# Loading x in 4 KB runs by quarters, ordering its nodes at the PSUM read, and moving the reads of the sums to other blocks

## The chip, the cores and the metric

The kernel runs on one core of one Trainium2 chip. The metric is the device time of one execution in microseconds, as the median of several runs. Lower is better.

## The reference, cut to what matters

x is 4096 x 128, adj is a 4096 x 4096 matrix of zeros and ones. Two graph layers follow each other, each with a residual sum and a layer norm.

```python
def L0(h, adj, W, a):                      # graph attention, H = 4 heads of FH = 32
    hp = (h @ W).reshape(n, H, FH)
    s, d = einsum('nhf,hf->hn', hp, a[:, :FH]), einsum('nhf,hf->hn', hp, a[:, FH:])
    e = leaky_relu(s[:, :, None] + d[:, None, :], 0.2)
    attn = softmax(where(adj > 0, e, -inf), axis=2)
    return elu(einsum('hij,jhf->ihf', attn, hp))
def conv(x, adj, eps, W, b):               # three layers
    h = adj @ x + (1 + eps) * (adj @ x)
    for i in range(3): h = relu(h @ W[i].T + b[i])
    return h
x = layernorm(x + L0(x, adj, W, a))
x = layernorm(x + concat(conv(x, adj, ..1), conv(x2, adj, ..2)) @ Wm.T + bm)
```

## The kernel before, in words

**Engines and order.** One block with hand-written programs for SyncE (SP, only DMA queues), GpSimd (POOL), TensorE (PE), ScalarE (ACT) and VectorE (DVE). Every order is written out by hand; the engines meet at semaphores.

**Chunks and blocks.** The 4096 nodes are NC = 8 chunks of 512. A chunk is K = 4 tiles of 128. In SBUF a node has the order "b c w k": partition b*32+w, chunk c, tile k. The attention runs over the 8 chunks n of target nodes, and inside each over the 8 blocks c of source nodes. PE's work for a block is 32 matmuls with the mask itself (L630, the "rows") and 64 matmuls with compared and masked heads (L623, the "heads"). In the last block of a chunk the two are mixed tile by tile, so that the four tiles of sums are finished one after the other.

**Who feeds PE.** For a block, ACT makes 9 of the 16 steps of comparison (`greater`, L882) and DVE the other 7 (`compare_block`, L1254). DVE then masks the block (`mask_group`, L1246), which releases the heads of the block. The blocks lie in a ring of RING = 4 places, so compare work of block c waits until PE has used block c-4.

**The sums.** At the end of a chunk its sums lie in the 8 PSUM banks. ACT reads one half of each tile (`evacuate`, L945), DVE the other half (`evacuate` and `evacuate_tile`, L1210), and then DVE turns a part of it (L1216). PE may write tile t of the next chunk only when both halves of tile t have been read (the waits on `act_evac` and `dve_evac` in `attend`, L706 to L708). When the last is read, POOL combines the sums (`combine`, L308 to L534) and adds them to the rows of x that lie in the tile `xs`. Where ACT and DVE do their reads of chunk n-1 is fixed in their programs: in chunk n, ahead of a certain block (`evac_at` on ACT, `c == 2` on DVE).

**The opening.** SP loads w and a, then x in eight DMAs (L363): two halves of the chunks, each in four blocks of 32 partitions, in runs of 2 KB. PE warms itself with WARM_OPENING = 22 matmuls of the identity (L586), waits for the first half of x, turns its 4 groups (L556) into four PSUM banks, projects three groups (L578), turns the second half, projects the rest. ACT (L855) and DVE (L1112) copy the turned groups from PSUM into `xT`, ACT (L861) and DVE (L1120, L1121, L1123) read the projections. Then PE makes the s rows (L601). POOL waits for the first half of x before it issues the first chunk of adj (L493, conversion to 8 bits in the DMA). Behind the opening DVE turns the four tiles of adj's first chunk (`turn`, L1147), SP loads a quarter of x2 behind each turned tile (L404), and x2 is split in two parts (ACT L915 and L919, DVE L1194) before PE can use it (L640). SP later stores turned masks (L392) and reads the s rows back (L374).

**The second layer** (L747, L729, L737, L805) is not touched by the diff.

## Time and profile before

| what | value |
| --- | --- |
| median of 3 runs | 713.16 us (711.66 to 714.66) |
| the profiled execution's own time | 714.43 us |
| its span, first to last instruction | 712.6 us |
| mean granted TensorE clock | 0.983 |
| PE busy | 681.0 us, 96% |
| DVE busy, ACT busy, POOL busy | 529.8, 517.0, 213.6 us |
| matmul lines L623, L630, L747 | 260.7, 236.4, 74.4 us |
| DMA moved | 61.73 MB |

The first thing to see in it is that PE is busy nearly all the time, and that the chain that ended last runs over PE for two thirds of the span. DVE and ACT are about three quarters busy over all, but nearly fully busy in the attention. Times in the trace are microseconds from the first instruction.

### The profile page before, as it was taken

Reading aid. Unit: us, or ns where it says so; the run is one execution under the profiler, and the core shown is the slowest. Engines: PE = TensorE matmul, PEld = TensorE weight load, DVE = VectorE, ACT = ScalarE, POOL = GpSimd, SP = SyncE. Lnnn points to the kernel's source line nnn. Section 1 sums busy time; section 2 is a strip of 40 time slices with the busy share of each in tenths; the row PEclk is TensorE's granted clock in tenths of the full one; section 3 lists DMA queues with packets and bytes.
Section 4 is the critical chain, followed back from the end, with each engine's and each line's share of the span. In section 5 each row is a group of like instructions: output and inputs, shape, how many; then the busy total and the mean of one; then the engine's idle time right before and its main releaser. Section 6 shows DMA issues by size and latency. Waiting matters only on the chain.

```text
span 712.6 us, 17307 instructions
## 1 busy us (share of the span) xinstructions
PE 681.0 (96%) x7263; PEld 563.1 (79%) x7263; DVE 529.8 (74%) x898; ACT 517.0 (73%) x737; POOL 213.6 (30%) x237
## 2 busy tenths in 40 slices
PE   8488999997999999999999999999999999999996
PEld 7388999996999999999999999998984444444454
DVE  3898999999998999799799889979987011111013
ACT  3789999997996999899699889969832232322243
POOL 4116605585045436607524142230502000000000
PEclk9879999998999999999999999999999999999998
DMA  8949989829609805921960110001006013443101
GB/s 177 100 126 235 106 77 233 81 18 234 62 1 225 88 2 180 108 27 50 197 68 2 60 17 2 2 10 23 2 14 253 16 41 136 148 149 114 34 15 30
DMA packets 47659, 61.73 MB, mean 87 GB/s; under 512 B 23136, under 2 KB 41184, under 8 KB 45152
## 3 DMA queue, kind: packets, MB, share of 16 engines
q0 software_dynamic: 18432, 16.79, 25.4%
q1 hardware_dynamic: 28960, 43.80, 19.5%
q8 instruction: 57, 0.93, 0.5%
q14 instruction: 18, 0.15, 0.1%
q10 hardware_dynamic: 192, 0.07, 0.0%
HBM read 94.11 MB, written 16.84 MB: 156 GB/s over the span
## 4 chain that ended last, share of the span: by engine, by line
PE 67%; DVE 9%; issue 1%; ACT 0%; DVEq 0%; ACTq 0%
PE ps L623 23%; PE ps L630 19%; PE ps L747 14%; DVE ring L1254 6%; PE ps L729 5%; DVE ring L1246 2%; PE ps L805 2%; PE ps L737 2%; PE ps L789 1%; DVE sums L1210 0%; PE ps L783 0%; PE ps L795 0%; DVE x_turned_sums L1216 0%; ACT s_all L1057 0%; DVE stats L1237 0%
## 5 line engine op out<-in xcount | busy, mean ns | idle before, releaser
L882 ACT ACTIVATE ring<-s_all,dbig 128x512 fp8e4<-128x512 f32 x576 | 416.9, 855 | 0.0
L623 PE MATMUL ps<-parts,ring 128*128 128x132 f16 x4096 | 260.7, 221 | 3.4 <-DVE ring L1246 3.4
L623 PEld LDWEIGHTS ps<-parts,ring 128*128 128x128 fp8e4 x4096 | 253.1, 97 | 6.8 <-issue 4.9
L630 PE MATMUL ps<-parts,maskT 128*128 128x260 f16 (+1 forms) x2048 | 236.4, 272 | 5.2 <-DVE sums L1210 4.0
L1254 DVE TENSOR_SCALAR ring<-s_all,dneg 128x512 uint8<-128x512 f32 x448 | 229.6, 608 | 0.1
L630 PEld LDWEIGHTS ps<-parts,maskT 128*128 128x128 fp8e4 x2048 | 193.3, 98 | 30.0 <-issue 5.7
L1246 DVE TENSOR_TENSOR ring<-ring,maskT 128x2048 int32<-128x2048 int32 x64 | 148.9, 2328 | 2.2 <-ACT ring L882 1.7
L493 POOL DMA_DIRECT2D mask<-in_adj_dram x128 | 83.2, 671 | 66.6 <-ACT uw L935 26.8
L1446 DVE TENSOR_TENSOR sums<-ps,xs 128x512 f32<-128x512 f32 x7 | 4.8, 691 | 117.8 <-PE ps L737 117.8
L747 PE MATMUL ps<-maskT,mask 128*128 128x512 fp8e4 x320 | 74.4, 387 | 0.0
L747 PEld LDWEIGHTS ps<-maskT,mask 128*128 128x128 f16 x320 | 30.6, 96 | 43.5 <-issue 5.1
L1011 ACT ACTIVATE s_all<-ps,bias 128x512 f32<-128x512 f32 x36 | 24.7, 687 | 47.9 <-PE ps L729 47.9
L308 POOL TENSOR_TENSOR sums<-sums 128x264 f32<-128x264 f32 x29 | 21.7, 778 | 96.2 <-DVE sums L1210 86.5
L331 POOL TENSOR_TENSOR sums<-sums,rden 128x512 f32<-128x512 f32 (+1 forms) x8 | 7.8, 976 | 121.7 <-DVE rden L1232 121.7
L945 ACT ACTIVATE sums<-ps 128x396 f32<-128x396 f32 x32 | 15.5, 496 | 36.7 <-PE ps L623 27.2
L729 PE MATMUL ps<-s_all,wt 128*128 128x512 f32 x84 | 39.5, 593 | 0.2 <-ACT s_all L1005 0.2
L1147 DVE STREAM_TRANSPOSE maskT<-mask 128x1024 int32<-128x1024 int32 x32 | 39.2, 1226 | 0.1
L1210 DVE COPY sums<-ps 128x392 f32<-128x392 f32 x32 | 17.5, 560 | 25.8 <-PE ps L623 18.0
L747 PE MATMUL ps<-ring,mask 128*128 128x512 fp8e4 x128 | 30.9, 387 | 0.0
L1014 ACT ACTIVATE std<-moments,ln_eps 128x4 f32<-128x4 f32 x6 | 1.8, 297 | 36.9 <-DVE moments L1454 36.9
L747 PEld LDWEIGHTS ps<-ring,mask 128*128 128x128 f16 x128 | 12.3, 96 | 19.0 <-issue 5.1
L729 PEld LDWEIGHTS ps<-s_all,wt 128*128 128x128 f32 x84 | 15.7, 188 | 13.9 <-issue 8.8
(137 smaller groups left out, 414.7 us busy)
## 6 DMA issues: line engine op xcount, KB each, us to landing
mask<-in_adj_dram POOLq DMA_DIRECT2D x128, 128.0 KB, 16.5
mask_words<-maskT SPq DMA_DIRECT2D x6, 2048.0 KB, 9.0
maskT<-mask_words SPq DMA_DIRECT2D x4, 2048.0 KB, 8.6
s_all<-s_rows SPq DMA_DIRECT2D x7, 1024.0 KB, 10.9
ring<-mask_words SPq DMA_DIRECT2D x2, 2048.0 KB, 10.9
xs<-in_x_dram SPq DMA_DIRECT2D x8, 256.0 KB, 7.1
mask<-in_L_gnn_x_dram SPq DMA_DIRECT2D x16, 128.0 KB, 2.6
x_sums<-x_turned_sums SPq DMA_DIRECT2D x128, 16.0 KB, 5.6
```

Source lines behind the costliest of these rows:

```text
L308: last = eng.tensor_tensor(full[:, t, :, 0:4:2, :], full[:, t, :, 0:4:2, :], full[:, t, :, 1:4:2, :], ALU.add)
L493: pool.dma_start(mask[b * Q:(b + 1) * Q, n % 2 * K + t, :].rearrange("w (b j) -> w b j", b=NB), adj_v[n, t, b]).then_inc(adj_landed[n % 2 ...
L623: mm = pe.matmul(ps[:, bank, at:at + HB], ringf8[:, c % RING, h, t * P:(t + 1) * P, k], head_parts[:, c * K + k, h], start=h in first, sto ...
L630: return pe.matmul(ps[:, 2 * t + 1, HB:HB + width], maskTf8[:, par, c, t * P:(t + 1) * P, k], z_x2_part[:, c * K + k, r, 0:width], start=s ...
L729: pe.matmul(ps[:, 4 + q, :], wt[:, q * L + l, :], hid[:, 2 * q + l % 2, :], start=True, stop=True).then_inc(mlp_done, 1)
L747: mm = pe.matmul(ps[:, 2 * par, :], ypart[:, c, q, k, :], masks[:, c, :, k], start=(c == 0 and k == 0 and q == 0), stop=(c == NC - 1 and k ...
L882: return act.activation(ringf8[:, c % RING, h, :, k], s_all[:, par, h, :], ACT.Relu, bias=dbig[:, c * K + k, h:h + 1], scale=STEP_GAIN, sa ...
L1011: act.activation(hid[:, 2 * q + (l + 1) % 2, :], ps[:, 4 + q, :], ACT.Relu, bias=bias[:, q * L + l:q * L + l + 1]).then_inc(hid_ready, 1)
L1147: dve.transpose(maskT[:, par, :, t * P:(t + 1) * P].rearrange("p c (b i) -> p b c i", b=NB), mask[:, par * K + t, :].bitcast(I32).rearrang ...
L1210: dve.tensor_copy(sums[:, t, BANK0:ACC], ps[:, 2 * t + 1, 0:ACC - BANK0]).then_inc(dve_evac, 1)
L1246: dve.tensor_tensor(ring[:, c % RING], ring[:, c % RING], maskT[:, par, c:c + 1, :].to_broadcast([P, H, CH]), ALU.bitwise_and).then_inc(b_ ...
L1254: last = dve.tensor_scalar(ring8[:, c % RING, h, :, k], s_all[:, par, h, :], dneg[:, c * K + k, h:h + 1], MASK_BYTE, ALU.is_gt, ALU.mult)
```

## The change

1. x is loaded with node = partition*32 + r (`x_runs`), 4 KB of each of the 128 partitions in each of four DMAs, one semaphore for each quarter. w and a go out on ACT's queue.
2. PE turns two groups for each landed quarter, into all eight PSUM banks, then waits for all copies, then projects all eight groups. The copies from PSUM (`turned_x`) write with a stride of 8 elements, so that `xT` has the old order.
3. `xs` is loaded a second time in the old order, by four DMAs on SP's queue behind the first store of a mask. POOL waits for it ahead of its load of adj's chunk 3, DVE ahead of the last combination.
4. POOL waits for the second quarter (as much of x as the first half was) before it loads adj. The warming is 10 matmuls in place of 22.
5. The reads of the sums of chunk n-1 in chunk n move. DVE: n = 2 from ahead of block 2 to behind the masking of block 0, n = 3 stays ahead of block 2, n > 3 from ahead of block 2 to ahead of block 3. In chunk 2 each block is also masked right behind its comparison instead of one block later. ACT: n = 3 from (block 1, step 5) to block 2, n = 4 from block 2 to (block 2, step 4), n > 4 from block 2 to block 3.

```diff
-WARM_OPENING = 22
+WARM_OPENING = 10
+        xT_of = xT.rearrange("f (c q u l) -> f l q c u", c=NC, q=NB * K, u=NB)
+        def turned_group(g):
+            return ps[:, g, :].rearrange("p (q c u) -> p q c u", q=NB * K, u=NB)
+        x_runs = x.rearrange("(p r) f -> p r f", r=NT)
 # banks of the projections
-            return 4 + 2 * (g % 2) if g < 4 else 2 * (g % 4)
+            return 2 * (g % 4)
 # SP
-            sp.dma_start(wext[:, 0:F], w).then_inc(w_landed, 16)
-            sp.dma_start(a_all, a.partition_broadcast(P)).then_inc(w_landed, 16)
-            for half in range(2):
-                for b in (0, 2, 1, 3):
-                    sp.dma_start(xs[b * Q:(b + 1) * Q, half * NT // 2:(half + 1) * NT // 2, :] ...
+            for q in range(K):
+                sp.dma_start(xs[:, q * NC:(q + 1) * NC, :].rearrange("p r f -> p (r f)"),
+                             x_runs[:, q * NC:(q + 1) * NC, :].rearrange("p r f -> p (r f)")
+                             ).then_inc(x_landed[q], 16)
             load_s(1, 1)
             load_chunk(1, 1)
+            sp.wait_ge(xt_turned, NC)
+            for b in (0, 2, 1, 3):
+                sp.dma_start(xs[b * Q:(b + 1) * Q, :, :].rearrange("p (c k) f -> p c (k f)", k=K),
+                             x_v[b]).then_inc(x_again, 16)
 # POOL
-            pool.wait_ge(x_landed[0], 16 * NB)
+            pool.wait_ge(x_landed[1], 16)
             pool.wait_ge(uw_ready, 2)
+            pool.wait_ge(x_again, 16 * NB)
 # PE
-            pe.wait_ge(x_landed[0], 16 * NB)
-            turn_x(range(NC // 2))
+            for q in range(K):
+                pe.wait_ge(x_landed[q], 16)
+                turn_x(range(q * NC // K, (q + 1) * NC // K))
             pe.wait_ge(w_src_ready, 1)
-            project(range(3))
-            pe.wait_ge(x_landed[1], 16 * NB)
-            turn_x(range(NC // 2, NC))
-            project(range(3, NC))
+            pe.wait_ge(xt_even, NC // 2)
+            pe.wait_ge(xt_odd, NC // 2)
+            project(range(NC))
 # ACT
-                act.activation(xT[:, g * CH:(g + 1) * CH], ps[:, g % (NC // 2), :], ACT.Copy).then_inc(xt_even, 1)
+                act.activation(xT_of[:, g], turned_group(g), ACT.Copy).then_inc(xt_even, 1)
+            act.dma_start(wext[:, 0:F], w).then_inc(w_landed, 16)
+            act.dma_start(a_all, a.partition_broadcast(P)).then_inc(w_landed, 16)
-                evac_at = {1: (1, 0), 2: (1, 0), 3: (1, 5)}.get(n, (2, 0))
+                evac_at = {1: (1, 0), 2: (1, 0), 3: (2, 0), 4: (2, 4)}.get(n, (3, 0))
 # DVE
-                dve.tensor_copy(xT[:, g * CH:(g + 1) * CH], ps[:, g % (NC // 2), :]).then_inc(xt_odd, 1)
+                dve.tensor_copy(xT_of[:, g], turned_group(g)).then_inc(xt_odd, 1)
                 for c in range(NC):
-                    if c == 2:
+                    if c == (2 if n == 3 else 3) and n > 2:
                         evacuate(n - 1)
                     compare_block(n, par, c)
-                    if c > 0:
+                    if n == 2:
+                        mask_group(n, par, c)
+                    elif c > 0:
                         mask_group(n, par, c - 1)
+                    if n == 2 and c == 0:
+                        evacuate(n - 1)
-                mask_group(n, par, NC - 1)
+                if n != 2:
+                    mask_group(n, par, NC - 1)
+            dve.wait_ge(x_again, 16 * NB)
```

## Rows read from the trace of the kernel before

**Rows 1.** The page: the chain that ended last, shares of the span.

```profile
PE 67%; DVE 9%; issue 1%; ACT 0%; DVEq 0%; ACTq 0%
```

**Rows 2.** Busy time by stage: opening and chunk 0, then chunks 1, 2, 5, 7.

```profile
core 0: us, PE busy (x) PEld busy (x) DVE busy (x) ACT busy (x) POOL busy (x), PEclk, DMA share, GB/s
0.00:107.00 107.00, 89.09 (x1081) 84.24 (x1081) 90.40 (x158) 87.44 (x114) 35.61 (x56) 0.94 0.90 137
107.00:170.70 63.70, 59.69 (x773) 55.99 (x771) 61.98 (x90) 57.43 (x86) 38.76 (x45) 0.99 0.78 134
170.70:232.70 62.00, 62.00 (x768) 57.27 (x769) 57.34 (x81) 53.81 (x77) 25.04 (x29) 0.95 0.62 110
352.60:412.60 60.00, 59.45 (x771) 55.88 (x769) 54.66 (x79) 54.38 (x77) 17.43 (x13) 1.00 0.32 45
```

**Rows 3.** In order of time, boundary of chunks 1 and 2; idle before in brackets.

```profile
160.47 6.52 DVE L1254 TENSOR_SCALAR ring<-s_all,dneg 128x512 uint8<-128x512 f32 x14
166.90 2.27 DVE L1246 TENSOR_TENSOR ring<-ring,maskT 128x2048 int32<-128x2048 int32 x1
169.88 1.96 DVE L1210 COPY sums<-ps 128x392 f32<-128x392 f32 x4
170.68 6.46 PE L630 MATMUL ps<-parts,maskT 128*128 128x260 f16 x32 [4.01 <-DVE sums L1210]
171.99 2.85 POOL L308 TENSOR_TENSOR sums<-sums 128x264 f32<-128x264 f32 x4 [8.05 <-DVE sums L1210]
172.58 7.81 DVE L1254 TENSOR_SCALAR ring<-s_all,dneg 128x512 uint8<-128x512 f32 x7
180.85 3.71 PE L630 MATMUL ps<-parts,maskT 128*128 128x260 f16 x32
182.48 2.90 DVE L1254 TENSOR_SCALAR ring<-s_all,dneg 128x512 uint8<-128x512 f32 x7
227.42 0.50 ACT L945 ACTIVATE sums<-ps 128x396 f32<-128x396 f32 x1 [4.41 <-PE ps L623]
227.42 0.57 DVE L1210 COPY sums<-ps 128x392 f32<-128x392 f32 x1 [0.94 <-PE ps L623]
```

**Rows 4.** Stretches behind that boundary and at 66 us (columns as in rows 2).

```profile
66.00:67.00 1.00, 0.57 (x11) 0.58 (x12) 1.00 (x3) 1.00 (x2) 0.34 (x1) 1.00 1.09 101
174.00:176.00 2.00, 2.00 (x11) 1.38 (x10) 2.00 (x3) 2.00 (x4) 1.82 (x3) 0.50 1.07 159
```

**Rows 5.** In order of time, start of chunk 5: PE's wait for a masked block.

```profile
361.89 2.27 DVE L1246 TENSOR_TENSOR ring<-ring,maskT 128x2048 int32<-128x2048 int32 x1
364.31 4.03 PE L623 MATMUL ps<-parts,ring 128*128 128x132 f16 x64 [0.55 <-DVE ring L1246]
```

**Rows 6.** DVE's waits, 346 to 353 us: total, times, longest.

```profile
DVE sums L1210 <- PE ps L623: 3.8, 3, 1.3
DVE sums L1210 <- PE ps L630: 1.3, 1, 1.3
```

**Rows 7.** In order of time, the opening.

```profile
1.67 3.92 SPq L363 DMA_DIRECT2D xs<-in_x_dram  x8
10.19 1.97 PE L556 MATMUL ps<-ident,xs 128*128 128x128 f32 x16 [1.38 <-DMA xs<-in_x_dram]
18.34 3.95 PE L578 MATMUL ps<-wext,mask 128*128 128x136 f32 x32 [0.25 <-DVE mask L1112]
```

**Rows 8.** The eight loads of x: issue ns, first and last start, landing.

```profile
L363 SPq DMA_DIRECT2D xs<-in_x_dram x8: 431/432/591, 1.7 to 5.1; - x8
DMA to landing us min/median/max: 4.5/7.1/9.4
```

**Rows 9.** The page's DMA issues: KB each, us to landing.

```profile
maskT<-mask_words SPq DMA_DIRECT2D x4, 2048.0 KB, 8.6
```

**Rows 10.** In order of time, PE's wait for the split x2.

```profile
66.43 7.32 PE L640 MATMUL ps<-parts,maskT 128*128 128x128 f16 x128 [1.63 <-DVE parts L1194]
```

**Rows 11.** adj's last load of chunk 1 (issued at 59.8), and its turning.

```profile
mask<-in_adj_dram POOLq DMA_DIRECT2D x1, 128.0 KB, 24.1
105.06 1.23 DVE L1147 STREAM_TRANSPOSE maskT<-mask 128x1024 int32<-128x1024 int32 x1
```

More of the change, by code:

```diff
@@ L169, in gat_gin_resnorm_kernel @@
         s_v = s_dram.rearrange("c h k i -> (c h k) i")
-        x_landed = [sem(f"x_landed{half}") for half in range(2)]
+        x_landed = [sem(f"x_landed{q}") for q in range(K)]
+        x_again = sem("x_again")
         w_landed = sem("w_landed")
@@ L358, in _ @@
         def _(sp):
-            sp.dma_start(wext[:, 0:F], w).then_inc(w_landed, 16)
-            sp.dma_start(a_all, a.partition_broadcast(P)).then_inc(w_landed, 16)
-            for half in range(2):
-                for b in (0, 2, 1, 3):
-                    sp.dma_start(xs[b * Q:(b + 1) * Q, half * NT // 2:(half + 1) * NT // 2, :].rearrange(
-                        "p (c k) f -> p c (k f)", k=K),
-                        x_v[b, :, half * NC // 2:(half + 1) * NC // 2]).then_inc(x_landed[half], 16)
+            for q in range(K):
+                sp.dma_start(xs[:, q * NC:(q + 1) * NC, :].rearrange("p r f -> p (r f)"),
+                             x_runs[:, q * NC:(q + 1) * NC, :].rearrange("p r f -> p (r f)")
+                             ).then_inc(x_landed[q], 16)
             for l in range(L):
@@ L549, in turn_x @@
                 for g in groups:
-                    if g >= NC // 2:
-                        if g % 2 == 0:
-                            pe.wait_ge(xt_even, g // 2 - 1)
-                        else:
-                            pe.wait_ge(xt_odd, g // 2 - 1)
                     for k in range(K):
-                        last = pe.transpose(ps[:, g % (NC // 2), k * P:(k + 1) * P], xs[:, g * K + k, :], ident[:])
+                        last = pe.transpose(ps[:, g, k * P:(k + 1) * P], xs[:, g * K + k, :], ident[:])
                     last.then_inc(xt_turned, 1)
@@ L561, in project @@
                 for g in groups:
-                    if g % 2 == 0:
-                        pe.wait_ge(xt_even, g // 2 + 1)
-                    else:
-                        pe.wait_ge(xt_odd, g // 2 + 1)
-                    if 2 <= g < 4:
-                        pe.wait_ge(xw_ready, g - 1)
-                        pe.wait_ge(ds_ready, g - 1)
-                    elif 4 <= g < 6:
-                        pe.wait_ge(xt_even, 4)
-                        pe.wait_ge(xt_odd, 4)
-                    elif g >= 6:
+                    if g >= 4:
                         pe.wait_ge(xw_ready, g - 3)
@@ L864, in projected @@
                     ACT.Copy).then_inc(xw_ready, 1)
-            turned_x(0)
-            turned_x(2)
-            projected(0)
-            projected(1)
-            projected(2)
-            turned_x(4)
-            turned_x(6)
-            for g in range(3, NC):
+            act.dma_start(wext[:, 0:F], w).then_inc(w_landed, 16)
+            act.dma_start(a_all, a.partition_broadcast(P)).then_inc(w_landed, 16)
+            for g in range(0, NC, 2):
+                turned_x(g)
+            for g in range(NC):
                 projected(g)
@@ L1124, in projected @@
                                   X, ALU.max, apply_absolute_value=True).then_inc(xw_top, 1)
-            turned_x(1)
-            turned_x(3)
-            projected(0)
-            projected(1)
-            projected(2)
-            turned_x(5)
-            turned_x(7)
-            for g in range(3, NC):
+            for g in range(1, NC, 2):
+                turned_x(g)
+            for g in range(NC):
                 projected(g)
```

## The prediction, made before the change was run

> **What bounds the kernel now.** I read the chain of work that ended last first: two thirds of it is PE [rows 1]. The table by stage says where PE is not the bound. In a middle chunk PE is busy 59.45 of 60.0 us, and DVE and ACT only 54.7 and 54.4: PE sets the pace [rows 2]. Chunk 1 leaves 4.0 us of PE unused, and chunk 2, with PE busy throughout, takes 2 us more than a middle one at a mean granted clock of 0.95 [rows 2]. These two belong together. In order of time, PE stands still 4.01 us at the start of chunk 2 for DVE's read of the sums of chunk 1. DVE compares two blocks (14 steps, from 160.47) and masks one (166.90), and only reads at 169.88, while the last tile of the sums was ready at about 166.7 (170.68 less 4.01) [rows 3]. After the standstill PE's next 32 matmuls take 6.46 us where the same 32 take 3.71 us later [rows 3]; the granted clock is 0.50 there [rows 4], the lower of the two levels (1.2 against 2.4 GHz). So this one boundary costs 4.0 + 2.7 = 6.7 us. The other boundaries have a smaller flaw: the heads of block 1 wait 0.55 us for the masked block, since DVE had waited for the sums ahead of comparing block 2 and masks block 1 behind that [rows 5]. I saw it five times, in chunks 3 to 7, 0.5 us each, 2.5 us together. The opening is bound by the arrival of x and then by PE: PE starts to turn at 10.19 and ends the projections at 18.34 + 3.95 = 22.3 us [rows 7]. From there a dense chain leads through DVE's products and turns, the x2 loads and the split of x2 to PE's first long run at 66.43 [rows 10]. Every wait in it is relative to the one before, so the end of the projections shifts all behind it one for one. From 66.43 to 166.7 PE does not stop.
>
> **Reads of chunk 1's sums (the large term).** New order on DVE: compare block 0 from 160.47, half of 6.52, 3.3 us, to 163.8; mask it, 2.3, to 166.0; read four tiles, 1.96, the first done at 166.5, the last at 168.0 [rows 3]. PE needs tile 0 at 166.7 and each other tile 0.9 us later (a quarter of 3.71), so it does not wait, and the heads of block 0 are masked already. The 4.0 us are gone and with them the low clock, 2.7 us. What is late next: POOL's combination now starts at 168.0 and not at 172.0, and DVE's seven comparisons beside it take 7.81 us where they take 2.90 without [rows 3]. So block 1 is compared from 168.6 (behind the turning) to 176.4 and masked at 178.6. PE gets there after one block (59.45 / 8 = 7.4 us) and one more run of rows (3.6), at 166.7 + 11.0 = 177.7. It waits 0.9 us, less than the 1.63 us wait of [rows 10], behind which the granted clock stayed at 1.00 [rows 4]. Sum: -4.0 - 2.7 + 0.9 = -5.8 us. The cover for DVE is thin: it has to do block 1 (2.9) and a row statistic (0.8) behind the read that it did ahead of it before, so it reaches the read of chunk 2's sums at 227.42 - 0.94 - 3.9 + 3.7 = 226.3, first tile read by 226.8, and PE now needs it at 166.7 + 59.4 + 0.9 = 227.0 [rows 2, 3]. I take 0.3 us for a likely miss: -5.5. Bounds: nothing missed, -6.5; DVE 2 us late, -3.5. ACT had 4.41 us in hand there [rows 3]; it loses 5.7 and four steps more (2.9) but needs the first tile only at PE's start, 5.3 us behind its being ready, so it just arrives.
>
> **Reads in chunks 3 to 7.** Chunk 3 keeps DVE's place, so its 0.5 us wait stays. From chunk 4 on, DVE compares block 2 and masks block 1 (2.9 + 2.3 = 5.2 us) in the time in which it waited for the sums, 3.8 + 1.3 = 5.1 us [rows 6]. The masked block 1 is then early by far, and the 0.5 us of chunks 4 to 7 go: -2.0. In exchange DVE comes to the first tile some 0.1 us ahead of PE's need, or just behind, in chunk 4; later it has its slack of 60.0 - 54.7 us back [rows 2]. ACT reads ahead of block 3, which the ring would not let it start sooner anyhow. I charge 0.8 us for these near misses: -1.2. Bounds -2.5 and +1.
>
> **The opening.** Before, x's loads are issued from 1.7 to 5.1 us; the first lands 4.5 us after its issue, at 6.2, the last 9.4 after, at 14.5 [rows 8]: 7 x 0.262 MB in 8.3 us, 221 GB/s, 1.2 us for 256 KB. Now the first load is issued at 0.7. With the old rate quarter one (0.52 MB) lands at 0.7 + 4.5 + 1.2 = 6.4 and the last 3 x 2.4 later, 13.6. The upper bound is a load of 2.1 MB on all 128 partitions that lands 8.6 us after issue [rows 9]; less the 4.5 of a first landing, taken as all latency, it could reach 500 GB/s, but I go no further than 8.6 for the whole, which is 9.3 for the last quarter. Between 9.3 and 13.6 I take 12.2, nearer the old loads, as adj's loads now start beside the third quarter, and read four times the bytes that they write. Behind the last quarter: two groups turned, 1.0 (half of 1.97), the last copy, 0.7, and all eight projections, 2 x 3.95, plus waits of 0.3 [rows 7]: 12.2 + 9.9 = 22.1 against 22.3. The strided write of the copy I leave at its price. So the opening gives -0.2, bounds -3.1 and +1.2: what the finer landing wins, the lost overlap (projections of the first half ran while the second was on its way) takes back. The 12 warming matmuls less cost nothing; PE waited for x behind them. adj is issued earlier by 1 to 2 us, hidden by DVE's order.
>
> One rule speaks against this part. In the rows, 4.0 us of standstill brought the low clock [rows 3, 4], while 1.38 us ahead of the first turning [rows 7] did not. The Trainium skill, page "TensorE: Matmul & The Clock Gate", section "HAM oscillation", describes kernels in which bursts of matmuls between waits for DMA run at the low clock each time. By that rule the opening, which now has four bursts of 1 us with gaps between, would make its projections at half clock; it is a rival below.
>
> **x a second time.** Four more DMAs on SP, about 0.5 us each, when SP has nothing due until 107 us, and 2.1 MB more, some 7 to 9 us of the DMA engines from about 52. Its landing is asked for first by POOL at 109. It delays adj's chunk 1: the last load lands at 59.8 + 24.1 = 84 [rows 11], then at up to 93, and DVE turns that tile at 105 [rows 11]. Hidden, with 12 us of cover.
>
> **Sum.** -5.5 - 1.2 - 0.2 = -6.9 us, against the profiled execution's own 714.43 (span 712.6): 707.5. The median of the runs is 1.3 below that execution, so for the median 713.16 - 6.9 = 706.3. About 0.5% (3.6 us) is what a measurement can tell from no change.
>
> **Rivals.**
> - The low clock in the opening. For: 4 bursts of 1 us in the 7 us in which x lands. Against: 1.38 us without work did nothing. Price as behind the standstill of chunk 2, 2.7 us: 709.0. The Trainium skill's page named above would have it so.
> - x lands fast, as 128 partitions at once. The opening gives 2.5 more: 703.8. For: [rows 9]. Against: the old loads already kept the DMA engines busy. The opposite, quarters no faster than halves, is the +1.2 bound, 707.7.
> - DVE is late at the moved reads. For: the margins of 0.1 us in chunks 3 and 4, and a slowed DVE beside POOL. Against: 5.1 us of waiting per chunk [rows 6]. A small miss, 1 us in four chunks, gives 710.3, no change that can be told.
> - Slower: the same reads late every time, so that PE waits at each of five boundaries for tile 0. It decides from 2.1 us each (5 x 2.1 = 10.5 against the 6.9 and the 3.6); at 3 us each it is 706.3 + 15 = 721. Against: DVE would have to lose all its slack per chunk.
> - The standstill does not go but moves into block 1 (mask late by 4 us and more): 713. DVE would have to be slowed twice as much as in [rows 3].
>
> **How the numbers follow.** Forecast 0.52, low clock 0.15, fast x 0.13, small misses 0.11, standstill moved 0.04, slower 0.05. The range leaves out the last two and a little of each end: 702 to 711.5. Faster by over 0.5% (below 709.6): forecast, fast x and most of the low clock, less some spread, 0.79. Same: 0.15. Slower: 0.06.
>
> **What the profile after would show.** PE goes from chunk 1 into chunk 2 without a wait for L1210; the rows of block 0 there run in 3.7 us at clock 1.00; a wait of about 1 us for L1246 in block 1. In chunks 4 to 7 no wait for L1246, DVE's waits for the sums shorter. PE's projections in one run from about 14 to 22 us; the split x2 used at about 66. Wrong if that last moves by over 3 us, or if PE's waits for L1210 or L945 return at later chunks.

## The result, and the profile after

| kernel | median us (lowest to highest) | ratio to before, 95% interval | span, mean granted clock |
| --- | --- | --- | --- |
| before, same set | 713.45 (711.66 to 714.66, 5 runs) | 1 | 712.6, 0.983 |
| after | 709.15 (707.17 to 709.50, 5 runs) | 0.9934 [0.9919, 0.9950] | 707.3, 0.981 |

The change made the kernel faster by 0.66%, 4.3 us by these medians; the forecast was 6.9 us less, 706.3, with a range of 702 to 711.5. The line numbers have moved: DVE's read of the sums is L1197 (was L1210), ACT's read L937 (L945), rows L625 (L630), heads L618 (L623), masking L1233 (L1246), comparing on DVE L1241 (L1254), copy of the turned x on DVE L1104 (L1112), projections L573 (L578).

First the page's chain that ended last, after, and below it a piece of the same chain in order of time, of the kernel before.

```profile
PE 66%; DVE 2%; ACT 0%; issue 0%; ACTq 0%; DVEq 0%
354.15 7.85 DVE ring L1254 x7
```

DVE held 9% of it [rows 1] and holds 2% now. About 10 us of the 9% (64 us) led to the standstill between chunks 1 and 2. The larger part were pieces like this one, a slow row of comparisons and the mask behind it, ahead of each of the five small waits in chunks 3 to 7.

The stages after, with the columns of [rows 2]: opening and chunk 0, then chunks 1, 2, 3 and 5.

```profile
0.00:107.50 107.50, 90.09 (x1061) 84.98 (x1062) 92.01 (x159) 90.14 (x116) 35.49 (x56) 0.92 0.92 156
107.50:167.40 59.90, 59.90 (x776) 56.49 (x775) 58.14 (x80) 53.54 (x79) 39.36 (x45) 1.00 0.79 122
167.40:228.70 61.30, 58.55 (x760) 54.90 (x759) 59.43 (x89) 61.30 (x89) 25.52 (x29) 1.00 0.59 106
228.70:289.70 61.00, 60.98 (x769) 56.83 (x770) 60.86 (x88) 55.70 (x79) 25.08 (x29) 0.97 0.67 117
349.00:408.30 59.30, 59.30 (x770) 55.97 (x769) 55.30 (x79) 54.90 (x78) 16.54 (x13) 1.00 0.25 39
```

Chunk 1 has no unused PE time any more (59.9 us against 63.7), chunk 5 is 0.7 us shorter. But chunk 2 has 2.75 us without PE work, and chunk 3 shows a mean granted clock of 0.97, as chunk 2 did before (0.95). The flaw of the boundary between chunks 1 and 2 has come back, smaller, one boundary later. In chunks 2 and 3 DVE is busy 59.4 of 61.3 and 60.9 of 61.0 us, and ACT 61.3 of 61.3 in chunk 2: there it is no longer PE alone that sets the pace.

The same in order of time after, from the end of chunk 1 to the start of chunk 3 (start, us, engine, line, idle before in brackets):

```profile
165.43 1.98 DVE L1197 COPY sums<-ps 128x392 f32<-128x392 f32 x4
166.24 3.82 PE L625 MATMUL ps<-parts,maskT 128*128 128x260 f16 x33
168.15 6.79 DVE L1241 TENSOR_SCALAR ring<-s_all,dneg 128x512 uint8<-128x512 f32 x7
175.05 3.04 DVE L1233 TENSOR_TENSOR ring<-ring,maskT 128x2048 int32<-128x2048 int32 x1
178.24 4.03 PE L618 MATMUL ps<-parts,ring 128*128 128x132 f16 x64 [0.77 <-DVE ring L1233]
192.98 2.29 DVE L1233 TENSOR_TENSOR ring<-ring,maskT 128x2048 int32<-128x2048 int32 x1 [0.86 <-ACT ring L874]
225.69 1.60 ACT L937 ACTIVATE sums<-ps 128x396 f32<-128x396 f32 x4
227.91 1.96 DVE L1197 COPY sums<-ps 128x392 f32<-128x392 f32 x4
228.72 5.37 PE L625 MATMUL ps<-parts,maskT 128*128 128x260 f16 x32 [2.00 <-DVE sums L1197]
```

Read it against [rows 3]. DVE reads the sums of chunk 1 at 165.43 and PE goes on at 166.24 without a bracket: 32 or 33 matmuls of rows in 3.8 us, where they had waited 4.01 us and then taken 6.46. One block later there is a new wait of 0.77 us. At the end of chunk 2, DVE comes to the sums at 227.91, while ACT has been reading since 225.69: PE stands still 2.00 us for DVE, and its 32 matmuls take 5.37 us in place of 3.71.

The same table after, for two short stretches: one in the projections and one behind that standstill.

```profile
16.00:18.00 2.00, 2.00 (x11) 2.00 (x10) 0.92 (x4) 0.61 (x2) 0.89 (x2) 0.50 1.12 105
230.00:232.00 2.00, 2.00 (x11) 1.36 (x10) 2.00 (x3) 2.00 (x4) 1.97 (x3) 0.50 1.03 317
```

The number behind POOL's busy time and count is the granted clock: 0.50 in the projections, 0.50 at 230 us, so the lower of the two levels in both places. Now the opening after, in order of time:

```profile
8.19 0.29 DVE L1091 TENSOR_TENSOR sums<-wext,sums 128x128 f32<-128x128 f32 x1 [8.19 <-DMA sums<-in_L_gnn_a_dram]
10.94 2.88 DVE L1104 COPY mask<-ps 128x512 f32<-128x512 f32 x3
13.96 9.32 PE L573 MATMUL ps<-wext,mask 128*128 128x136 f32 x64 [2.11 <-DVE mask L1104]
32.81 14.50 SPq L409 DMA_DIRECT2D mask<-in_L_gnn_x_dram  x16
```

and the grouped rows after of x's four loads and of the copies out of PSUM (lowest, median and highest ns of one, then first and last start):

```profile
DMA to landing us min/median/max: 4.4/7.1/8.6
L1104 DVE COPY mask<-ps x4: 1067/1068/1069, 10.0 to 12.7; 128x512 f32<-128x512 f32 x4
L850 ACT ACTIVATE mask<-ps x4: 1077/1077/1084, 7.3 to 11.5; 128x512 f32<-128x512 f32 x4
```

x is there by 10.8 us, 3.7 us earlier than before (5.1 + 9.4 [rows 8]). PE then waits 2.11 us for DVE's copies and projects in one run of 9.32 us; it ends at 23.28, where the two runs of before ended at 22.29.

The executions of one kernel differ in such details. after_again is the kernel after, unchanged, run once more (709.04 us). Of its trace, in order of time, the start of chunk 3:

```profile
228.53 3.71 PE L625 MATMUL ps<-parts,maskT 128*128 128x260 f16 x32 [1.78 <-DVE sums L1197]
240.58 4.03 PE L618 MATMUL ps<-parts,ring 128*128 128x132 f16 x64 [0.93 <-DVE ring L1233]
```

Here PE stands still 1.78 us for the sums and keeps its clock (3.71 us), and it waits 0.93 us more for a masked block, where the trace above has no wait. So the lateness of DVE is in both traces, and the low clock in one.

**Where the time went**, from the traces of before and after. Gained: standstill at chunk 2 4.0, low clock behind it 2.7, small waits of chunks 3 to 7 2.5, opening up to the split x2 0.15. Given back: wait in block 1 of chunk 2 0.8, standstill at chunk 3 2.0, low clock behind it 5.37 - 3.71 = 1.7. Sum -9.35 + 4.5 = -4.9 us, against a difference of the spans of 5.3.

### The profile page after: what moved, and what is told of

Read it like the earlier page. It is cut to its first block, busy times and chain, and to the rows that moved or that the text cites. A ratio compares the mean times of both kernels' runs of the same rounds, so it can differ in the third digit from the quotient of the medians.

```text
span 707.3 us, 17257 instructions
## 1 busy us (share of the span) xinstructions
PE 679.9 (96%) x7239; PEld 563.4 (80%) x7239; DVE 531.0 (75%) x898; ACT 520.7 (74%) x737; POOL 209.0 (30%) x237
## 4 chain that ended last, share of the span: by engine, by line
PE 66%; DVE 2%; ACT 0%; issue 0%; ACTq 0%; DVEq 0%
PE ps L618 22%; PE ps L625 20%; PE ps L742 14%; PE ps L724 5%; PE ps L800 2%; PE ps L732 2%; DVE ring L1241 1%; PE ps L784 1%; PE ps L778 0%; PE ps L790 0%; DVE ring L1233 0%; ACT s_all L1049 0%; DVE stats L1224 0%; DVE stats L1443 0%; DVE sums L1439 0%
## 5 line engine op out<-in xcount | busy, mean ns | idle before, releaser
L618 PE MATMUL ps<-parts,ring 128*128 128x132 f16 x4096 | 260.7, 221 | 0.8 <-DVE ring L1233 0.8
L618 PEld LDWEIGHTS ps<-parts,ring 128*128 128x128 fp8e4 x4096 | 253.4, 97 | 3.1 <-issue 1.0
L625 PE MATMUL ps<-parts,maskT 128*128 128x260 f16 (+1 forms) x2048 | 236.8, 273 | 4.2 <-issue 2.2
L1241 DVE TENSOR_SCALAR ring<-s_all,dneg 128x512 uint8<-128x512 f32 x448 | 227.8, 605 | 10.1 <-PE ps L618 9.9
L625 PEld LDWEIGHTS ps<-parts,maskT 128*128 128x128 fp8e4 x2048 | 194.3, 99 | 28.5 <-issue 4.7
L1233 DVE TENSOR_TENSOR ring<-ring,maskT 128x2048 int32<-128x2048 int32 x64 | 151.8, 2372 | 5.5 <-ACT ring L874 4.5
L937 ACT ACTIVATE sums<-ps 128x396 f32<-128x396 f32 x32 | 14.0, 484 | 13.8 <-PE ps L618 9.8
L581 PE MATMUL ps<-ident 128*128 128x128 f32 x48 | 9.8, 393 | 12.4 <-DVE sums L1157 10.6
## 6 DMA issues: line engine op xcount, KB each, us to landing
s_all<-s_rows SPq DMA_DIRECT2D x7, 1024.0 KB, 12.2
```

The costliest lines, as they stand in the source:

```text
L618: mm = pe.matmul(ps[:, bank, at:at + HB], ringf8[:, c % RING, h, t * P:(t + 1) * P, k], head_parts[:, c * K + k, h], start=h in first, sto ...
L625: return pe.matmul(ps[:, 2 * t + 1, HB:HB + width], maskTf8[:, par, c, t * P:(t + 1) * P, k], z_x2_part[:, c * K + k, r, 0:width], start=s ...
L1233: dve.tensor_tensor(ring[:, c % RING], ring[:, c % RING], maskT[:, par, c:c + 1, :].to_broadcast([P, H, CH]), ALU.bitwise_and).then_inc(b_ ...
L1241: last = dve.tensor_scalar(ring8[:, c % RING, h, :, k], s_all[:, par, h, :], dneg[:, c * K + k, h:h + 1], MASK_BYTE, ALU.is_gt, ALU.mult)
```

## The experiments

My theory: the moved reads bring the whole gain, the new opening nothing, and what is missing of the forecast lies in DVE's work in chunk 2, which is late for the next read. The rivals: the opening's low clock is the missing part; the second load of x costs time in the DMA engines; the strided copies do.

### The two halves of the change, each alone

reads_only is the kernel before with the new places of the reads (`evac_at` on ACT, DVE's loop of chunk n). opening_only is the kernel after with the old places.

```diff
 # opening_only, against after
-                evac_at = {1: (1, 0), 2: (1, 0), 3: (2, 0), 4: (2, 4)}.get(n, (3, 0))
+                evac_at = {1: (1, 0), 2: (1, 0), 3: (1, 5)}.get(n, (2, 0))
-                    if c == (2 if n == 3 else 3) and n > 2:
+                    if c == 2:
                         evacuate(n - 1)
                     compare_block(n, par, c)
-                    if n == 2:
-                        mask_group(n, par, c)
-                    elif c > 0:
+                    if c > 0:
                         mask_group(n, par, c - 1)
 # ... and the two other places with n == 2 as in the kernel before
```

> The kernel before with the moved reads of the sums alone. Theory (the whole gain is that of the moved reads, the opening is worth nothing): against the kernel before, 4.0 us of standstill and 2.7 us of low clock go at chunk 2, 0.8 us of a new wait comes, 2.0 us of standstill and 1.7 us of low clock come at chunk 3, 2.5 us of small waits go in chunks 3 to 7, so -4.7 us, ratio 0.993, and PE stands still about 2 us at the start of chunk 3 as in the changed kernel. Rival (the opening took back 1 us or more of the gain, since its projections end 1 us later): -5.7 us or better, ratio 0.992 or lower, clearly below the changed kernel's 0.9934.

> The kernel before with the new opening and the second load of x alone. Theory: the projections end 1.0 us later, adj lands 3 us earlier, and PE's first run on the split x2 starts within 0.3 us of the kernel before's 66.4; total within 0.5 us of the kernel before, ratio 0.9995 to 1.0005. Rival (the 1.2 us won back behind the projections were chance): the split x2 is used 1 us later, total +1 us, ratio 1.0015.

reads_only: 708.42 us, ratio 0.9917 [0.9904, 0.9930]. opening_only: 713.49, ratio 0.9998 [0.9987, 1.0008]. The reads bring the whole gain, and the opening with the second load of x, alone, is worth nothing that can be measured. PE's waits in order of time, of reads_only (where the line of the rows is L630 and DVE's read L1210 still):

```profile
168.31 1.93 PE L630 MATMUL ps<-parts,maskT 128*128 128x260 f16 x16 [0.52 <-DVE sums L1210]
229.67 2.60 PE L630 MATMUL ps<-parts,maskT 128*128 128x260 f16 x22 [0.91 <-DVE sums L1210]
```

and of opening_only:

```profile
14.01 9.13 PE L573 MATMUL ps<-wext,mask 128*128 128x136 f32 x64 [2.06 <-DVE mask L1104]
170.33 5.37 PE L625 MATMUL ps<-parts,maskT 128*128 128x260 f16 x32 [3.99 <-DVE sums L1197]
```

The standstill of 4 us belongs to the old order and the slow projections to the new opening. In reads_only the wait at chunk 3 is 0.91 us and brings no low clock, but PE waits 0.5 to 0.9 us at four places of chunks 2 and 3. DVE is as short of time there as in the kernel after; where it misses differs from one trace to the next.

The expectation for reads_only was met in part. The standstill of 2 us at chunk 3 didn't come, and the ratio is the rival's (0.992 or lower) and not the theory's (0.993). Beside the new opening the reads may thus be worth about 1 us less (0.9934 and 0.9932 against 0.9917); the intervals overlap, so this is not shown, and reads_and_lag below doesn't show it either.

### Masking one block later again in chunk 2

In the kernel after, DVE stood 1.1 us in chunk 2 for ACT's comparisons, since each block is now masked right behind DVE's own share. From block 2 on the masking goes back by one block.

```diff
 # lag_masks, against after
                     compare_block(n, par, c)
-                    if n == 2:
+                    if n == 2 and c < 2:
                         mask_group(n, par, c)
-                    elif c > 0:
+                    elif c > (2 if n == 2 else 0):
                         mask_group(n, par, c - 1)
-                if n != 2:
-                    mask_group(n, par, NC - 1)
+                mask_group(n, par, NC - 1)
```

> The changed kernel with the masks of chunk 2 one block behind their comparison again from block 2 on (blocks 0 and 1 are masked at once as in the changed kernel). Theory (DVE comes 1.2 us after PE's need at chunk 3 because each mask right behind its comparison waits for ACT's part, 1.6 us of waits in all): DVE does not wait for ACT in chunk 2, reaches the sums 1.5 us earlier, PE's standstill at chunk 3 falls from 2.0 to about 0.4 us and the low clock behind it (1.7 us) goes: -3.3 us against the changed kernel, ratio to the kernel before 0.989. Rival (it is the extra comparison and the row statistic behind the read, 3.7 us of work, and the masks lengthened beside POOL): DVE arrives at best 0.5 us earlier, PE still stands still 1.5 us, total within 1 us of the changed kernel.

708.65 us, ratio 0.9928 [0.9915, 0.9940]: not to be told from after. The total waits of DVE in chunk 2 (166.5 to 228.7 us: total, times, longest), of this kernel:

```profile
DVE sums L1197 <- PE ps L625: 1.3, 1, 1.3
DVE sums L1197 <- PE ps L618: 0.9, 1, 0.9
```

In this trace the mechanism works: DVE waits for ACT no more, and comes to the sums of chunk 2 before they are ready. The standstill at chunk 3 is gone. In order of time, of the same kernel:

```profile
14.00 7.65 PE L573 MATMUL ps<-wext,mask 128*128 128x136 f32 x64 [2.11 <-DVE mask L1104]
60.12 4.48 DVE L1181 SCALAR_TENSOR_TENSOR parts<-mask,x2top,parts 128x4096 f16<-128x4096 f32 x1 [1.25 <-ACT parts L911]
165.33 2.93 PE L625 MATMUL ps<-parts,maskT 128*128 128x260 f16 x25 [0.39 <-DVE sums L1197]
177.60 4.03 PE L618 MATMUL ps<-parts,ring 128*128 128x132 f16 x64 [1.15 <-DVE ring L1233]
186.15 4.03 PE L618 MATMUL ps<-parts,ring 128*128 128x132 f16 x64 [0.98 <-DVE ring L1233]
```

But the late masks make the heads of block 2 of chunk 2 wait, 0.98 us. The work is the same, and PE waits for it at another place. The forecast of 3.3 us did not come true in the median. The traced execution took 706.16 us, the fastest of the five, so it doesn't show what the median execution waits for.

The first two lines are a thing by themselves. Behind the same wait of 2.11 us as in the kernel after, the projections kept the clock (7.65 us), and they end 1.6 us earlier, at 21.65. The split x2 is ready 1.6 us earlier too, at 64.60 against 66.22. Here the gain in the opening went through.

### Reading the sums ahead of a mask in chunk 3

```diff
 # read_before_mask, against after
-                    if c == (2 if n == 3 else 3) and n > 2:
+                    if c == 3 and n > 3:
                         evacuate(n - 1)
                     compare_block(n, par, c)
+                    if n == 3 and c == 1:
+                        evacuate(n - 1)
```

> The changed kernel with DVE's read of chunk 2's sums, in chunk 3, moved from behind the masking of block 0 and the row statistic to ahead of them (right behind the comparison of block 1). Theory (PE waits 2.0 us at chunk 3 only for DVE's place in its order): the read starts 3.0 us earlier, PE does not wait, the clock stays at its higher level, the mask of block 0 still comes ahead of its heads: -3.7 us against the changed kernel, ratio to the kernel before 0.988. Rival (the wait moves to the heads of block 0, whose mask is now 2 us later): PE waits there 1 us or more, and the gain is under 2 us.

710.85 us, ratio 0.9962 [0.9950, 0.9974]: slower than after, with whose interval it meets only at 0.9950. In order of time, of this kernel:

```profile
226.11 1.49 DVE L1197 COPY sums<-ps 128x392 f32<-128x392 f32 x3
240.06 2.28 DVE L1233 TENSOR_TENSOR ring<-ring,maskT 128x2048 int32<-128x2048 int32 x1
242.49 3.72 PE L618 MATMUL ps<-parts,ring 128*128 128x132 f16 x59 [2.47 <-DVE ring L1233]
```

The sums are read 1.8 us earlier (226.11 against 227.91), and no wait stands at the boundary. The mask of block 1 of chunk 3 then comes at 240.06 and PE waits 2.47 us for it, one block later than the rival had it. A read that is moved ahead moves the lateness behind it; it doesn't remove it.

### The opening's low clock

after_again stands here to compare with. warm_gap fills PE's gap ahead of the projections with matmuls of the identity.

```diff
 # warm_gap, against after
                 turn_x(range(q * NC // K, (q + 1) * NC // K))
+            pe.wait_ge(xt_even, 1)
+            keep_warm(6, 0)
             pe.wait_ge(w_src_ready, 1)
```

> The changed kernel once more, beside the others of this set. Every theory: 4 to 5.5 us below the kernel before, ratio 0.992 to 0.995. Theory (what the moved reads win shrinks when the opening is early, since DVE does not come earlier with PE): at or above the kernel with the moved reads alone (ratio 0.9917), PE stands still near 2 us at chunk 3. Rival (it was chance): ratio 0.9917 and no such wait.

> The changed kernel with 6 matmuls of the identity into PSUM bank 0 between the last turned group and the first projection. Theory (the 2.1 us without work behind sparse bursts bring the low clock, and the projections' 9.3 us hold 1.4 us of it): projections in 7.9 us as before, the tail of the opening 1.4 us earlier, total down by at most 1.4 us against the changed kernel, or by less where PE then waits for DVE at chunks 2 and 3. Rival (the clock was low before the gap, from the sparse bursts): no change, projections 9.3 us.

after_again: 709.04 us, ratio 0.9932 [0.9915, 0.9949], with its 1.78 us of standstill as its theory had it. warm_gap: 709.00 us, 0.9930 [0.9917, 0.9943]. In order of time, of warm_gap:

```profile
14.12 7.65 PE L573 MATMUL ps<-wext,mask 128*128 128x136 f32 x64 [0.95 <-DVE mask L1106]
26.87 0.39 POOL L508 PARTITION_ALL_REDUCE topall<-top  x1 [9.95 <-issue]
27.30 0.29 DVE L1144 TENSOR_TENSOR d_cols<-d_cols,topall 128x128 f32<-128x128 f32 x1 [1.83 <-POOL topall L508]
```

The warming did its work: 7.65 us in place of 9.32, and the projections end at 21.8. So here it was the gap, and not the short bursts before it, that the low clock needed. But nothing came out of it. The maximum of the projections (`top`) was ready at about 23.9, and POOL's reduction over the partitions (L508) began at 26.87, with "issue" as the reason, which means that no wait is seen. DVE waited 1.83 us for it, about the whole gain. Why POOL began so late the traces don't show.

### Copies without the stride

This kernel leaves the order of the nodes out: the turned x is copied in the order in which it lies in PSUM, so that its nodes stand in other places.

```diff
 # contiguous_copies, against after (act.activation the same way)
-                dve.tensor_copy(xT_of[:, g], turned_group(g)).then_inc(xt_odd, 1)
+                dve.tensor_copy(xT[:, g * CH:(g + 1) * CH], ps[:, g, :]).then_inc(xt_odd, 1)
```

> The changed kernel with the copies of the turned groups written contiguously; the nodes in the turned x are then in another order, so the output is not the reference's. Theory (writing with a stride of 32 bytes costs 1.07 us where 0.69 on DVE and 0.60 on ACT were paid): copies 0.69 and 0.60 us again, projections start 1.5 us earlier (four copies of DVE in a row), at 12.5, and their clock stays high or falls for less. Rival (the copies are slow because PSUM's eight banks are read while PE writes others): still about 1.07 us.

708.04 us, ratio 0.9928 [0.9915, 0.9940]. Of this kernel, the copies on DVE, the projections and DVE's wait for POOL:

```profile
L1104 DVE COPY mask<-ps x4: 677/680/692, 9.9 to 11.9; 128x512 f32<-128x512 f32 x4
12.70 7.65 PE L573 MATMUL ps<-wext,mask 128*128 128x136 f32 x64 [0.87 <-DVE mask L1104]
25.92 0.29 DVE L1142 TENSOR_TENSOR d_cols<-d_cols,topall 128x128 f32<-128x128 f32 x1 [1.89 <-POOL topall L508]
```

So the stride costs 0.39 us for a copy on DVE (1.07 against 0.68) and 0.48 on ACT (1.08 against 0.60), 1.3 us at the start of the projections, and the low clock behind the longer wait. Of these 3 us at the projections' end (23.28 against 20.35), 1.4 us are left where PE needs the split x2 (DVE ends it at 64.84 against 66.22), and the median doesn't show even that beyond its interval. Again POOL's reduction starts 3 us behind its input.

### No second load of x

This kernel leaves out the second load, so that the residual sums take the rows of x in the wrong order.

```diff
 # no_second_load, against after
-            sp.wait_ge(xt_turned, NC)
-            for b in (0, 2, 1, 3):
-                sp.dma_start(...).then_inc(x_again, 16)
-            pool.wait_ge(x_again, 16 * NB)
-            dve.wait_ge(x_again, 16 * NB)
```

> The changed kernel without the second load of x; the residual sum and the norms then take rows of x in the wrong order, so the output is not the reference's. Theory (the second load is hidden): within 0.5 us of the changed kernel, adj's chunk 1 lands 5 to 8 us earlier, no wait of PE or DVE changes. Rival (its 2.1 MB slow the masks' path to PE in chunks 1 and 2, or DVE's reads of SBUF): 1 us or more faster.

708.07 us, ratio 0.9922 [0.9909, 0.9935], against 0.9932 [0.9915, 0.9949] of the same kernel with it. The loads do delay others. The DMA issues from 59.0 to 60.3 us (KB each, us to landing), the last of adj's chunk 1, of this kernel:

```profile
mask<-in_adj_dram POOLq DMA_DIRECT2D x2, 128.0 KB, 23.6
```

where the kernel after has 28.9 in the same stretch. The delay is 5.3 us and the cover was 12 us. PE's waits are of the same kind as elsewhere, in order of time, of this kernel:

```profile
240.20 1.97 PE L613 MATMUL ps<-parts,ring 128*128 128x132 f16 x30 [0.92 <-DVE ring L1228]
```

The second load is hidden within what can be measured; by the medians it costs at most about 1 us.

### Less work for DVE in chunk 2

This kernel leaves out seven comparisons, the first of DVE's in each of blocks 1 to 7 of chunk 2 (about 0.41 us each, 2.9 us).

```diff
 # seven_steps_less, against after
-                for k, h in steps[act_count(n, c):]:
+                for k, h in steps[act_count(n, c) + (1 if n == 2 and c > 0 else 0):]:
```

> The changed kernel with DVE making 6 of its 7 comparisons in blocks 1 to 7 of chunk 2; it leaves out 7 of the chunk's comparisons, so the output is not the reference's. Theory (what is missing of the forecast is DVE's pace in chunk 2: it comes 1.2 us after PE's need at chunk 3): DVE has 7 x 0.41 = 2.9 us less to do, PE's 2.0 us standstill at chunk 3 and the low clock behind it (0 to 1.7 us) go, the wait for the mask of block 1 (0.8 us) shrinks by 0.4: 2.4 to 4 us below the changed kernel, ratio near 0.988 to 0.990. Rival (DVE waits for ACT in chunk 2, so less work of its own only lengthens those waits): the standstill falls by less than 1 us, ratio 0.992 or more.

705.41 us, ratio 0.9884 [0.9866, 0.9901]: 3.4 us less than after_again by the ratios, and the intervals don't touch. In order of time, of this kernel:

```profile
167.08 3.71 PE L625 MATMUL ps<-parts,maskT 128*128 128x260 f16 x32 [0.64 <-ACT sums L937]
224.96 1.48 DVE L1197 COPY sums<-ps 128x392 f32<-128x392 f32 x3
227.29 0.57 DVE L1197 COPY sums<-ps 128x392 f32<-128x392 f32 x1 [0.84 <-PE ps L625]
```

DVE comes to the sums of chunk 2 at 224.96, 2.95 us earlier than after, and even waits for the last tile. 2.9 us of work taken from DVE in one chunk give 3.4 us of the whole; by the ends of the intervals it is at least 1.0 us. This tells the theories apart: none of the three edits to the opening and the second load gave more than 0.1% beside after_again, and this one gave 0.5%. DVE's work in chunk 2 is what the missing gain went to.

The traces say the same. Added up from 107 to 345 us, PE's waits are 2.6 to 4.0 us in the ten traces of kernels with the moved reads that keep all of the comparisons, wherever the waits fall; 4.95 us in read_before_mask; and 1.7 us here. The first of the waits that are left here is for ACT.

### Putting the pieces together

reads_and_lag is reads_only with the edit of lag_masks, the old opening kept.

> The kernel before with the moved reads, and the masks of chunk 2 a block behind again from block 2 on. Theory (an earlier DVE is worth what PE still waits for it): the kernel with the moved reads alone had 0.5 + 0.9 + 0.9 + 0.9 us of waits in chunks 2 and 3; one of them, at chunk 3's start (0.9), goes, and a little comes in chunk 2's block 2: 0 to 1 us below it, ratio 0.990 to 0.992. Rival (the old opening is the worse base, as adj lands 3 us later): at or above the changed kernel's 0.993.

708.29 us, ratio 0.9926 [0.9912, 0.9940], the rival's number, again with waits of 0.5 to 1.0 us at four places of chunks 2 and 3. The two orders of masking can't be told apart, and neither can the two openings under them (0.9928 for lag_masks).

opening_mended is after with lag_masks and warm_gap, DVE's first copy ahead of its work on w, and adj asked for one quarter earlier.

```diff
 # opening_mended, against after, beside the two edits above
+            turned_x(1)
             dve.wait_ge(w_landed, 32)
-            for g in range(1, NC, 2):
+            for g in range(3, NC, 2):
                 turned_x(g)
-            pool.wait_ge(x_landed[1], 16)
+            pool.wait_ge(x_landed[0], 16)
```

> The changed kernel with four edits: masks of chunk 2 a block behind from block 2 on, 6 matmuls ahead of the projections to keep the clock, DVE's copy of group 1 ahead of its work on w, and adj issued at the first landed quarter in place of the second. Theory (the projections end at 21.8 with the clock kept, and what then holds the opening is adj's second tile, which lands near 27.9; issued 1.5 us earlier it lands near 26.5): the split x2 is ready 1 to 1.5 us earlier, and with the lag DVE follows for about half of it: 1.5 to 2 us below the changed kernel, ratio 0.990 to 0.991. Rival (DVE's pace in chunks 1 to 3 takes all that the opening gives): as the lagged kernel alone, ratio 0.993.

707.71 us, ratio 0.9911 [0.9896, 0.9925]. In order of time, of this kernel:

```profile
13.77 7.65 PE L573 MATMUL ps<-wext,mask 128*128 128x136 f32 x64
23.70 0.40 POOL L508 PARTITION_ALL_REDUCE topall<-top  x1 [9.34 <-DVE top L1129]
49.31 3.62 ACT L909 ACTIVATE parts<-mask 128x4096 f16<-128x4096 f32 x1 [3.13 <-DMA mask<-in_L_gnn_x_dram]
```

The projections are faster by 1.7 us and the reduction starts at once, with a true wait for `top` in its bracket. DVE ends its fourth turn at 43.68, but ACT, which waits for x2, can only begin at 49.31, 5.6 us later (3.8 in after). The split x2 is ready at 66.18, as in after (66.22). The gain in the opening was lost in the x2 loads. The ratio is the theory's, but not by its way, and the interval overlaps that of lag_masks, which the rival named.

balanced also moves comparisons between ACT and DVE: ACT takes more where DVE is late and fewer where it has to come to its own read.

```diff
 # balanced, against opening_mended, in act_count
             if n > 1:
-                return ACT_STEPS
+                return {(2, 1): 11, (2, 6): 8, (2, 7): 8, (3, 2): 10, (3, 6): 8}.get((n, c), ACT_STEPS)
```

> The kernel with the mended opening, and five entries of the split of comparisons between ACT and DVE changed: ACT makes 11 steps instead of 9 in chunk 2's block 1 and 10 in chunk 3's block 2, where DVE's step costs about 1 us beside POOL, and 8 in blocks 6 and 7 of chunk 2 and block 6 of chunk 3, where it costs 0.4 us. Theory (PE still waits for DVE's pace, 1.1 + 1.0 us in blocks 1 and 2 of chunk 2 and 0.5 in block 1 of chunk 3, all made in the slow stretches): these 2.6 us of waits fall to under 0.7, about 2 us below the kernel with the mended opening, ratio near 0.988. Rival (ACT is as late as DVE there, and its later blocks take the gain back): PE waits as long for blocks in which DVE waits for ACT, ratio 0.991.

706.44 us (705.78 to 706.87, 4 runs), ratio 0.9901 [0.9884, 0.9918], span 704.9: the fastest by the medians of the kernels that do the whole computation, 7 us ahead of before and some 2.3 us ahead of after by the ratios, nearer the rival's 0.991 than the theory's 0.988. PE's waits in order of time, of this kernel:

```profile
167.22 3.71 PE L627 MATMUL ps<-parts,maskT 128*128 128x260 f16 x32 [1.25 <-DVE sums L1200]
186.38 3.78 PE L620 MATMUL ps<-parts,ring 128*128 128x132 f16 x60 [0.63 <-DVE ring L1236]
287.58 1.60 PE L627 MATMUL ps<-parts,maskT 128*128 128x260 f16 x13 [0.85 <-DVE sums L1200]
```

There is no standstill at chunk 3 and no low clock; 1.25 + 0.63 + 0.85 us and one of 0.24 are left, 3.0 us. In opening_mended it was 2.6 us, so the waits have moved and not shrunk. What this trace has ahead of opening_mended's, 0.7 us of the span, is there before any of it: the split x2 is ready at 65.33 and not at 66.18. The shifted comparisons show no gain of their own.

## Why the prediction was right, and which of its steps were not

The direction, the range and the place of the gain were right; the time was 2.9 us too low. Of these, 1.3 us are not in the kernel: the forecast for the profiled execution was 707.5, and it took the median to lie 1.3 below, as before the change; after it the profiled execution was the median, 709.15. The other 1.6 us are steps of the sum. Point by point:

- **The boundary of chunks 1 and 2: right.** The read was forecast from 166.0 to 168.0 and ran from 165.43 to 167.41; the 4.0 us and the 2.7 us of low clock went. The other traces with the moved reads are less clean: in nine of eleven PE waits 0.4 to 0.7 us there (1.25 in balanced), for DVE's read or for ACT's, which the forecast left out there. The wait in block 1 was forecast at 0.9 us and was 0.77: the comparisons beside POOL took 6.79 us and not 7.81, the mask 3.04 and not 2.3, so that the block was masked at 178.1 (forecast 178.6).
- **DVE's read of the sums of chunk 2: mis-sized, and this is the missing gain.** The term was "I take 0.3 us for a likely miss"; it measured 2.00 us of standstill and 1.66 us of low clock behind it, together 3.7, and 1.78 us without low clock in after_again. DVE was forecast there at 226.3 and came at 227.91. It started 0.5 us earlier than forecast behind the mask of block 1, so it lost 2.1 us on the way: 1.1 us in two waits for ACT's comparisons, which the forecast left out though the diff masks each block at once; 0.5 us in comparisons (26.3 us for eight groups of seven, where seven groups took 22.9 before and one takes 2.9); the rest in gaps, since a mask right behind its own comparison starts 0.1 us after that ends, where the mask of the block before started 0.1 us ahead of that end. PE's need came 0.3 us earlier than forecast (226.7). With a margin of 0.2 us, each of these counted in full. The rival "DVE is late at the moved reads" is what came true, at one boundary and not at four.
- **That DVE's pace is the cause: shown.** Less work there gave 3.4 us (seven_steps_less), other orders of the same work nothing (lag_masks, reads_and_lag) or a loss (read_before_mask). That a shift to ACT helps is not shown: balanced is 0.7 us ahead of opening_mended by the ratios, with intervals that overlap and no less waiting in its trace.
- **Chunks 3 to 7: right in the main.** -1.2 us was forecast, with 0.8 charged for near misses. In the traces of after and after_again no wait of PE is left in chunks 4 to 7; four of the other traces have one of 0.3 to 0.9 us at the start of chunk 4, the near miss that was charged for. The 0.5 us wait of chunk 3, which was to stay, is gone in the trace of after, which makes it the bound of -2.5, but that is luck: it is 0.93 us in after_again and at least 0.47 in nine others.
- **The opening: about nothing, as forecast, but by another way.** x landed by 10.8, about midway between the 12.2 that was taken and the bound of 9.3. "The strided write of the copy I leave at its price" was wrong, 1.07 for 0.68 us on DVE and 1.08 for 0.60 on ACT, shown by contiguous_copies. The Trainium skill, page "SBUF — State Buffer", section "Door 1: The DMA port swizzle", says that an access which moves on to a new 16-byte line of SBUF pays a penalty. By that rule, which the prediction should have weighed, each of the copy's writes (32 bytes apart) pays it, and these rows agree. w and a landed later on ACT's queue beside x's loads, and DVE began its work on w at 8.19 us (5.78 before), its copies behind that. The projections ran in 9.32 us, forecast 7.9. They ended at 23.28, not 22.1. That the sum for the opening came out near nothing all the same is luck.
- **"Every wait is relative to the one before, so the end of the projections shifts all behind it one for one": wrong as a rule.** They ended 1.0 us later, and the split x2 came 0.15 earlier. From the end of DVE's fourth turn to ACT's start on x2 it took 4.9 to 5.0 us in the three traces with the old opening and 3.75 to 4.2 in nine with the new one, whose first x2 loads are issued at about 32.7 and not at about 36. In opening_mended, with the projections 1.9 us earlier, it took 5.6, and 5.0 in balanced. In lag_masks the shift did go through one for one, 1.6 us at each step. What sets this time is open: an edit to the opening can be paid or met there.
- **The low clock in the opening: the rival came true in its place, and not in its price.** It was priced at 2.7 us for 709.0, and the median is 709.15, but this agreement is chance: it cost 1.67 us at the projections, and its removal in warm_gap gave nothing in the median. The projections ran in 9.1 to 9.3 us in six of seven traces with this gap; in the seventh, lag_masks, they took 7.65. The rule of the Trainium skill, page "TensorE: Matmul & The Clock Gate", section "HAM oscillation", is about waits for DMA between bursts; these six traces agree with its outcome, a low clock behind a wait, but the wait was for DVE's copies.
- **The second load of x: right.** Hidden, as far as the medians can tell; the last load of adj's chunk 1 took 5.3 us longer, within the 9 us allowed and the cover of 12.
- **Slower, or the standstill whole in another place:** no trace shows either, though read_before_mask shows how the second would look, with 2.47 us.

## What to carry to other kernels

When a standstill is removed that gave a second engine time to catch up, work out that engine's arrival at the next place where it is needed, waits included, and set it against the clock's price there: a margin of 0.2 us over 60 us of its work is none. Where an engine is busy for 97% of a stage, moving its reads about moved the wait, and less work removed part of it; before handing work to another engine, look whether that one has slack in the same stage. An earlier end in the opening is worth nothing before the trace shows that it reaches the next stage.

## What the runs showed of the hardware that I had not expected

- Writing a copy from PSUM with a stride of 8 four-byte elements costs more on both engines: for 128 x 512 elements 1.07 us against 0.68 on DVE, 1.08 against 0.60 on ACT.
- The same wait of 2.11 us ahead of the projections was followed by the low clock in one trace (9.32 us) and not in another (7.65). Later, 2.00 and 4.0 us of standstill brought it, 1.78 us did not.
- At about 45 us, ahead of the first rows of chunk 0, PE is idle once more. In six traces it was idle for 1.9 to 2.3 us and the 64 matmuls behind took 5.3 to 5.5 us; in three it was idle for longer, 2.45 to 2.63 us, and they took 3.84 us. The length of the gap alone doesn't decide. Of after and of after_again, in order of time:

```profile
45.65 5.36 PE L625 MATMUL ps<-parts,maskT 128*128 128x132 f16 x64 [2.20 <-issue]
45.60 3.84 PE L625 MATMUL ps<-parts,maskT 128*128 128x132 f16 x64 [2.62 <-issue]
```

- What the low clock cost behind the same 4.0 us of standstill also differed: 2.75 us before (6.46 for 3.71), 1.66 us in opening_only (5.37 for 3.71).
- A reduction over the partitions on POOL began 3 us behind its input in warm_gap and contiguous_copies, at 26.87 and 25.50, with no wait to be seen, and 0.1 us behind it in opening_mended, where POOL had issued adj's loads by 14.4; in lag_masks, with the projections as early as in warm_gap, it was 0.8 us. Its cause is open.
- adj's loads of 128 KB took 28.9 us to land with x's second load before them and 23.6 without it (24.1 before [rows 11]).
